# Attention stage of a two-layer kernel: query chunks outermost, softmax denominators summed on TensorE, reciprocals taken in place

## What was changed

- **Order.** The query chunk becomes outermost: n = (c, m, h). A step is one key block of one chunk, four tiles of 512 queries, two slots. `pr` holds eight steps. `acc` is one bank instead of two.
- **Denominators.** POOL adds only pairs of steps, one 128 x 2048 addition per four slots (`add_pair`), into two alternating buffers; PE multiplies each pair sum by the ones and accumulates four of them in the bank `den` (`denominators(k)`, between the two scores of every fourth slot). ACT copies `den` to `dnm` once per chunk; DVE inverts it in place, four times 128 columns, one in each of four slots (6 to 9 and 22 to 25); POOL multiplies (`divide`). The folds, the DRAM tensor and the loads back are gone, and so are DVE's additions.
- **Remainders.** `split` moves from DVE to POOL. SP stacks the fp16 rows as soon as ACT wrote them (16 of the 24 DMAs) and the remainders when POOL has them.
- **Maxima.** `mring` has three buffers; `mhi` is written from PSUM directly and `mlo` in one instruction from PSUM, without `mrow`.
- **Banks.** q, k, v and the transposed maxima share the single bank `wbank` instead of two of `wring`: a tile waits until the one before it has been read.
- **Output.** The attention output is stored per group and chunk (four DMAs of an area instead of one).

```diff
-            QK_AT = (DSLOT + 2, DSLOT + 10)
+            QK_AT = (NT + 3, NT + 11)
...
+            STEPS = NT * CH
+            SUMS = STEPS // 2
+            CSUMS = SUMS // CH
+            DEN_AT = 8
+            NUM_SLOT = (SLOTS // CH + 1, 1)
+            DEN_SLOT = (DEN_AT + 4 * (CSUMS - 1) + 1, DEN_AT + 4 * (SUMS - 1) + 1 - SLOTS)
+            RP = 4
+            Y_SUM = (6, 2)
+            QL_SUM = 3
...
                     def stack(j, odd, g):
-                        sp.wait_ge(s_hl, j * 4 + (2 * g + 2))
...
+                        sp.wait_ge(s_qke, qcount(j, g, QKN))
+                        for dst, r, src, t in ((qs2, 0, qkh, 0), (ks2, 0, qkh, 1), (qs2, 2, qkh, 0), (ks2, 1, qkh, 1),
+                                               (qs2, 1, qkl, 0), (ks2, 2, qkl, 1)):
+                            if src is qkl:
+                                sp.wait_ge(s_hl, j * 4 + (2 * g + t + 1))
+                            for h in range(HQ):
+                                sp.dma_start(dst[HD * r:HD * r + HD, odd, g, h, :], src[HD * h:HD * h + HD, t, :]
                                              ).then_inc(s_stk[g], 16)
...
+                    def add_pair(i, g, k):
+                        gp.wait_ge(s_e, i * (HG * EXN) + (E0 + g * EXN + (k + 1) * 2 * HQ))
+                        if k >= 2 or g or not isinstance(i, int) or i:
+                            gp.wait_ge(s_den, i * (HG * SUMS) + (g * SUMS + k - 1))
+                        gp.sem_inc(s_gate, 1)
+                        m = 2 * k % NT
+                        gp.tensor_tensor(psum[:, k % 2, :, :].rearrange("p h n -> p (h n)"),
+                                         pr[:, m, :, :].rearrange("p h n -> p (h n)"),
+                                         pr[:, m + 1, :, :].rearrange("p h n -> p (h n)"), ALU.add).then_inc(s_pa, 1)
...
+                            for k in range(SUMS):
+                                add_pair(i, g, k)
+                                if k == 1 and g == 0 and not last:
                                     gp.wait_ge(s_v, i * NT + NT)
                                     gp.sem_inc(s_gate, 1)
                                     normalise(i + 1)
+                                if k == Y_SUM[1] and not (first and g == 0):
+                                    divide(*before)
+                                if k == Y_SUM[0]:
+                                    divide(i, g, 0)
+                                if not last and k == QL_SUM:
+                                    for t in range(2):
+                                        split(i + 1, g, t)
...
+                    def weights_free(i, g, step):
+                        act.wait_ge(s_pv, i * (HG * STEPS) + (g * STEPS + step - NT + 2))
+                        if step % 2 == 0:
+                            act.wait_ge(s_pa, i * (HG * SUMS) + (g * SUMS + (step - NT) // 2 + 1))
...
-                        dve.tensor_copy(mhi[:, g, :], mrow[:, g, :]).then_inc(s_ms, 1)
+                        dve.tensor_scalar(mhi[:, g, :], wbank[0:HQ * NT, 0:P], 1.0 / MS, None,
+                                          ALU.mult).then_inc(s_ms, 1)
                         dve.wait_ge(s_ms, j * (2 * HG) + (2 * g + 1))
-                        dve.tensor_tensor(mlo[:, g, :], mrow[:, g, :], mhi[:, g, :], ALU.subtract).then_inc(s_ms, 1)
+                        dve.scalar_tensor_tensor(mlo[:, g, :], wbank[0:HQ * NT, 0:P], 1.0 / MS, mhi[:, g, :],
+                                                 ALU.mult, ALU.subtract).then_inc(s_ms, 1)
...
+                    def recip(i, g, c, part):
+                        dve.wait_ge(s_dn, i * (HG * CH) + (g * CH + c + 1))
+                        cols = slice(part * 512 // RP, (part + 1) * 512 // RP)
+                        dve.reciprocal(dnm[:, c, cols], dnm[:, c, cols]).then_inc(s_rc, 1)
...
+                                if 0 < slot - DEN_SLOT[0] <= RP:
+                                    recip(i, g, 0, slot - DEN_SLOT[0] - 1)
+                                if 0 < slot - DEN_SLOT[1] <= RP and not (first and g == 0):
+                                    recip(*before, slot - DEN_SLOT[1] - 1)
...
                     def v_tile(i, t):
-                        if t >= 2:
-                            pe.wait_ge(s_ve, i * NT + (t - 1))
...
+                        if t:
+                            pe.wait_ge(s_ve, i * NT + t)
...
-                        if n >= 2 or g or not isinstance(j, int) or j:
-                            pe.wait_ge(s_mf, mcount(j, g, n - 1))
-                        pe.matmul(mring[n % 2][:, :], qs2[0:96, odd, g, h, t * P:(t + 1) * P],
+                        if n >= 3:
+                            pe.wait_ge(s_mf, mcount(j, g, n - 2))
+                        elif n == 0 and (g or not isinstance(j, int) or j):
+                            pe.wait_ge(s_mf, mcount(j, g, 0))
+                        pe.matmul(mring[n % 3][:, :], qs2[0:96, odd, g, h, t * P:(t + 1) * P],
...
+                    def denominators(i, g, k):
+                        pe.wait_ge(s_pa, i * (HG * SUMS) + (g * SUMS + k + 1))
+                        if k % CSUMS == 0 and (g or k or not isinstance(i, int) or i):
+                            pe.wait_ge(s_dn, i * (HG * CH) + (g * CH + k // CSUMS))
+                        for h in range(HQ):
+                            mm = pe.matmul(den[HD * h:HD * h + HD, :], ones[:, :], psum[:, k % 2, h, :],
+                                           start=k % CSUMS == 0, stop=k % CSUMS == CSUMS - 1,
+                                           tile_position=(0, HD * h))
                         mm.then_inc(s_den, 1)
...
+                                pair(0)
                                 if g == 0:
                                     for t in share(slot, *V_AT, NT):
                                         v_tile(i, t)
...
+                                if slot % 4 == 0:
+                                    k = (slot - DEN_AT) // 4
+                                    if k >= 0:
+                                        denominators(i, g, k)
+                                    elif not (first and g == 0):
+                                        denominators(*before, k + SUMS)
+                                pair(1)
                                 if not last:
                                     for n in share(slot, *QK_AT, QKN):
                                         qk_tile(i + 1, g, n)
...
+                                if slot % 2:
+                                    if slot > 1:
+                                        weigh(i, g, slot // 2 - 1)
```

More of the change, by code:

```diff
@@ L372, in _ @@
                     over_areas(sp, body)
-                    fold_den(NA - 1, 1)
-                    spread_recip(NA - 1, 1)
-                    sp.wait_ge(s_yo, NA * HG * CH)
-                    store(ya_d, NA - 1, yo_all, s_out)
-                    sp.wait_ge(s_out, 16 * NA)
+                    store_out(NA - 1, 1, 1)
+                    for c in range(CH):
+                        sp.wait_ge(s_out[c], 16 * NA * HG)
                     sp.wait_ge(s_vout, 16 * HG * NA)
@@ L406, in body @@
                     def body(i, odd, first, last):
                         for g in range(HG):
-                            for m in range(1, NT):
-                                for h in range(HP):
-                                    add(i, g, m, h)
-                                if m == 1 and g == 0 and not last:
+                            before = (i, 0, 1) if g else (i - 1, 1, 1)
+                            for k in range(SUMS):
+                                add_pair(i, g, k)
+                                if k == 1 and g == 0 and not last:
@@ L414, in body @@
                                     normalise(i + 1)
+                                if k == Y_SUM[1] and not (first and g == 0):
[5 more added lines that the diff above has]
+                                        split(i + 1, g, t)
                     normalise(0)
+                    for g in range(HG):
+                        for t in range(2):
+                            split(0, g, t)
                     over_areas(gp, body)
+                    divide(NA - 1, 1, 1)
                 @block.scalar
@@ L597, in _ @@
                     over_areas(dve, body)
-                    recip(NA - 1, 1)
-                    divide(NA - 1, 1)
+                    for part in range(RP):
+                        recip(NA - 1, 1, 1, part)
                 @block.tensor
@@ L718, in body @@
                                         v_tile(i, t)
-                                if not (first and g == 0):
-                                    if slot == DSLOT:
-                                        denominators(*before, g and last)
+                                if slot % 4 == 0:
[5 more added lines that the diff above has]
+                                pair(1)
                                 if not last:
@@ L741, in _ @@
                     over_areas(pe, body)
```

(6 more changed lines are left out.)

311 lines of the change are left out of this document (113 added, 198 removed).

## The computation

```
x = x + layer0(groupnorm(x))
  q, k, v = batchnorm(conv1x1(x))
  attn = softmax(q^T k / sqrt(32))        # 1024 x 1024 per head and area
  out  = v attn^T
  y    = proj(out + batchnorm(conv7x7_depthwise(v)))
x = x + layer1(groupnorm(x))               # deformable 3x3 convolution
```

## Where the time went without the edit

| | us |
|---|---|
| median of 3 runs (lowest, highest) | 5312.63 (5306.08, 5320.89) |
| time of the profiled execution | 5317.18 |
| its span, first to last instruction | 5315.3 |
| busy PE / DVE / ACT / POOL over the span | 4278.5 / 3865.0 / 2382.3 / 3244.9 |
| mean granted PE clock | 0.916 of full |

### Profiler output for the unedited kernel

The page is one execution under the profiler, slowest core; times in us unless marked ns, Lnnn a source line. Parts: engine busy times, 40 slices in busy tenths (PEclk is TensorE's granted clock), DMA queues, the critical chain, the costliest instruction groups (busy, mean ns, idle before and its releaser), DMA issues. The chain is left out here.

```text
span 5315.3 us, 77363 instructions
## 1 busy us (share of the span) xinstructions
PE 4278.5 (80%) x18884; PEld 1786.1 (34%) x18884; DVE 3865.0 (73%) x6758; ACT 2382.3 (45%) x4441; POOL 3244.9 (61%) x1968
## 2 busy tenths in 40 slices
PE   1888888888888888888876999586888888888787
PEld 0222222222222222222215764233444444444443
DVE  5887878888878788888850028127888888888887
ACT  1355555555555555555540015324444444444444
POOL 0466766666666667666671211217777777777776
PEclk9799998998999989999888999798999999999999
DMA  4111111111111111111107658869999999999998
GB/s 157 40 47 42 41 45 53 55 36 49 40 50 57 37 45 45 45 57 43 36 20 302 248 226 300 227 166 368 382 380 372 373 384 374 378 360 381 368 379 323
DMA packets 309427, 974.58 MB, mean 183 GB/s; under 512 B 53025, under 2 KB 86433, under 8 KB 290513
## 3 DMA queue, kind: packets, MB, share of 16 engines
q0 software_dynamic: 165888, 604.05, 29.4%
q1 hardware_dynamic: 143184, 366.62, 20.8%
HBM read 814.17 MB, written 104.96 MB: 173 GB/s over the span
## 5 line engine op out<-in xcount | busy, mean ns | idle before, releaser
L403 POOL TENSOR_TENSOR psum<-psum,pr 128x1024 f32<-128x1024 f32 x576 | 1495.7, 2615 | 410.9 <-ACT pr L471 401.8
L515 DVE TENSOR_REDUCE nmx<-mring 128x1 f32<-128x512 f32 x2048 | 1305.3, 681 | 447.9 <-PE mring L647 439.9
L471 ACT ACTIVATE pr<-ering 128x512 f32<-128x512 f32 x2048 | 1150.9, 598 | 1009.7 <-PE ering L667 1003.5
L1369 POOL DMA_INDIRECT gat<-gather_table,idc x1152 | 1333.5, 1158 | 430.8 <-issue 347.2
L1485 PE MATMUL pac<-smt,wds 128*128 128x512 f32 x2304 | 1101.1, 623 | 25.9 <-ACT smt L1384 25.9
L647 PE MATMUL mring<-ks,qs 96*128 96x512 f16 x2048 | 870.9, 425 | 248.8 <-DVE nmx L515 240.6
L667 PE MATMUL ering<-qs,ks 98*128 98x512 f16 x2048 | 840.8, 419 | 157.7 <-DMA qs<-mlo 118.4
L1384 ACT COPY smt<-ptr 128x512 f32<-128x512 f32 x576 | 335.5, 582 | 832.5 <-PE ptr L1497 831.5
L1437 DVE SCALAR_TENSOR_TENSOR pbb<-gat,wtc,pa 128x256 f32<-128x256 f32 x1152 | 511.1, 480 | 260.8 <-ACT pa L1394 233.9
L1497 PE MATMUL ptr<-cst,sm 128*128 128x128 f32 x2304 | 372.2, 287 | 319.1 <-DVE sm L1451 318.2
L679 PE MATMUL acc<-pr,vt 128*32 128x512 f32 x4096 | 603.4, 664 | 0.0
(11 more groups left out here) (133 smaller groups left out, 2846.0 us busy)
## 6 DMA issues: line engine op xcount, KB each, us to landing
toep<-toe SPq DMA_DIRECT2D x32, 2048.0 KB, 7.5
gather_table<-pix SPq DMA_DIRECT2D x64, 512.0 KB, 8.4
va<-v_pixel_major SPq DMA_DIRECT2D x40, 512.0 KB, 13.9
gat<-gather_table,idc POOLq DMA_INDIRECT x1152, 6.4
xs<-xa SPq DMA_DIRECT2D x16, 1024.0 KB, 4.7
xin<-xa SPq DMA_DIRECT2D x16, 1024.0 KB, 4.9
qs<-qkh SPq DMA_DIRECT2D x256, 64.0 KB, 2.0
ks<-qkh SPq DMA_DIRECT2D x256, 64.0 KB, 2.0
```

The costliest lines, as they stand in the source:

```text
L403: gp.tensor_tensor(psum[:, g, h, :], pr[:, 0, h, :] if m == 1 else psum[:, g, h, :], pr[:, m % 2, h, :], ALU.add).then_inc(s_pa, 1)
L471: act.activation(pr[:, m % 2, h, c * 512:(c + 1) * 512], ering[n % 2][:, :], ACT.Exp).then_inc(s_e, 1)
L515: dve.tensor_reduce(nmx[:, g, n // CH, n % CH:n % CH + 1], mring[n % 2][:, :], AX.X, ALU.max, negate=True).then_inc(s_mf, 1)
L1369: gp.indirect_dma_start(gat[:, r, :, :].rearrange("p q c -> p (q c)"), None, tab, bass.IndirectOffsetOnAxis(ap=idc[:, e, u:u + 1], axis=0) ...
```

## Timing with the edit

New time over old: 0.9485, so faster.

The changed kernel takes 5046.32 us (median of 4 runs, 5036.28 to 5049.05) where the kernel before takes 5316.76 beside it (5306.08 to 5321.13): a ratio of 0.9485 with a 95% interval of 0.9467 to 0.9504. Forecast was 5055. The profiled execution took 5046.74 us with a span of 5044.6, and its mean granted clock is 0.956 where it was 0.916.

The account below looks back on a forecast made before the run. DVE's long instructions and what PE loses behind them were taken as the bound. Gains of 237 us (15 areas x 15.8), 7 and 15, less 5, make 254 off 5317.2; forecast 5055, range of 8 in 10 4965 to 5215.

Parts of the forecast that it names:

- The area: One attention area, load of x to load of x: 148.0 us forecast, 15.8 less than 163.8.
- holds that I couldn't list: PE holds below 0.16 us, in no idle column: 1.5 us added per group, ten of them.
- Its hold: PE held in slots 6 to 9 and 22 to 25, where DVE adds a reciprocal: 1.4 us per group.
- The v bank: Group 0: v tiles wait in the single bank until DVE adds the previous shift; 3.8 us.
- The turn: Group to group: the last four slots need 6.5 us of PE and ACT, 1.4 over PE's work.
- the 0.5 at pair 4: POOL's fourth pair sum, behind both remainders, holds PE some 0.5 us per group.
- The two terms for exponentials: PE holds per group: 1.75 us in seven short slots, 1.0 for an exponential behind a q/k evacuation.
- The wait disappears: First score of the next group no longer waits for the maximum rows, 3.69 us before.
- The clock did not stay at 0.92: Rival: PE's clock stays near 0.92, 10 x 15.5 = 155 us lost, time 5210; chance 0.18.
- POOL was not late: Rival: pair sums or remainders late, PE waits at ones, 4 us per group, time 5180; chance 0.14.
- The reciprocal does not wait for POOL: Rival: each quarter-row reciprocal loses 1.9 us beside POOL, 15 us per group, time 5520; chance 0.08.
- The rule weighed: Skill's rule of elementwise work on VectorE: remainders on DVE would save 15 us, time 5040; forecast kept 5055.

Follow-up runs that it names:

- e10: The changed kernel with v's shift after the slot's first reduction, all 16 areas written out, and reciprocals of 64 columns in eight slots: 4896.13 us, ratio 0.9230.
- e5: The changed kernel with DVE adding the shift of a v tile after the slot's first reduction, not after all: 4960.62 us, ratio 0.9338.
- e8: The changed kernel with four unused DVE additions of 256 columns at each of seven places per group: 5689.04 us, ratio 1.0710.
- e3: The changed kernel with mrow put back, so that mhi and mlo read SBUF: 5049.17 us, ratio 0.9515.
- e2: The changed kernel with two mring buffers instead of three: 5127.41 us, ratio 0.9648.
- e1: The changed kernel with the remainders (split) on DVE again, in slots 17 and 19: 5087.18 us, ratio 0.9579.
- e7: The changed kernel with every multiplication by ones issued twice: 5264.76 us, ratio 0.9908.

## Afterwards

### Why the prediction was right

**The area.** Forecast 148.0, measured 147.9, but not by the sum as it stood. In the area from 1063.09 to 1208.49 (last `weigh` of one group to that of the next, 1140.77 between them) group 0 takes 77.7 us and group 1 67.7: my 77.6 and 67.4 without the 1.5 per group for holds that I couldn't list. Those 3.0 were too much, and the loop's turn, 2.1 in the mean over the seven areas (147.9 less 145.8), was missing. There is a slip as well: PE's work of 59.1 us in group 1 should be 58.5 by its own terms (50.7 for half an area without v and ones, and 7.8), and so 65.4 for 66.0 in group 0. Put right, the sum would have given 146.8; and the holds that PE really had, 9.2 us in group 1, are 1 more than the 8.25 that I listed. That the area came out within 0.1 us is luck: the errors cancel. Without the slip the forecast would have been some 18 us lower, with the same mechanism.

**The terms.** The reciprocal at 0.94, interpolated between 0.34 and 1.75, took 0.942 in the median of 256. Ones at 0.98 with 0.09 for the change of weights: 1.00 from their start to the next score and 0.09 more ahead of them (1142.30 to 1143.30, and 0.31 for the tile before, in the kernel after). Its hold was charged 1.4 per group; e10 gives back 1.65. The v bank was charged 3.8 and cost 4.15 (e5). The turn was charged 1.4 over PE's work; its rows give (0.74 - 0.22) up to 1205.29, (1.08 - 0.44) up to 1207.69 and (0.50 - 0.22) inside the 0.88 us of the last two scores, 1.4 together. Pair sums took 4.53 for 4.7; `denominators` waited on POOL once, 2.7 us, so the 0.5 at pair 4 was not there. The two terms for exponentials, 1.75 and 1.0, have no experiment of their own. DVE was busy 98 us, under the 110 named.

**The wait at the turn.** "The wait disappears" held for the maximum rows. Of its two reasons the missing addition counts (e8), while `mhi` and `mlo` from PSUM were worth 2.9 us in all (e3). What the step missed is what stood behind them: the loop's instruction wait, which the transfer had covered in the kernel before (PE waited for the maximum rows 3.9 to 4.0 us at the loop's turns, 666 to 1649 us, and 3.5 at the other turns between areas), and which now costs 4.8 us at six turns, 29 in all.

**Edges.** The last group was to gain 15; its tail shrank by 16.4. The start was to lose 5; the first maximum tile comes 9.9 us later (139.3 for 129.4) and the first score 1.5 (181.9 for 180.4), as the third buffer gave most of the rest back: with two (e2) the first score comes at 187.7.

**The sum.** 254 us were forecast, 244 of them in the scores; scores 250.1, tail 16.4 and start -1.5 give 265.0, and the stages behind another 5.7, by which the span is 270.7 shorter. Those 5.7 come from no part of the change that I know of. How the 250.1 divide is shown in part: the third buffer is worth 83.4 (e2), the splitting from PSUM 2.9 (e3), the remainders on POOL nothing that can be told from noise (e1). What the missing additions, the new order and the higher clock gave one by one, no run separates; e8 shows only that additions beside pair sums bring back both waits.

**The rivals.** The clock did not stay at 0.92: it is 1.00 inside an area and, from 200 us to the last score, falls only behind the loop's wait; in e10, which has no loop, it is 1.00 over that whole stretch. (What the Trainium skill, TensorE: Matmul & The Clock Gate, A second HAM failure mode, says of cycling through banks did not come about: `v_tile` and `qk_tile` go through one bank, `max_unit` through three, at 1.00.) POOL was not late. The reciprocal does not wait for POOL: its largest of 256 is 0.953 us. The rival took its price from `mhi`, which does wait, though it has one input in SBUF as the reciprocal has. So the number of inputs alone does not decide; what does is not shown, and the fold's 0.335 to 0.354 had been the right row.

**The rule weighed.** e1's scores are 1.4 us longer than those of the kernel after: the remainders cost nothing on POOL and would have saved nothing on DVE, as no pair sum but one was late. By the Trainium skill's rule (GPSIMD Engine Reference, Engine selection), as the prediction worked it out, e1 should have been 15 us faster; the measurement decides against it here, although each remainder does take 2.13 us on POOL and 1.22 on DVE, not far from the factor of two that the page gives.

### What to carry to other kernels

Where the engine on the path has no slack, sum its work by pitches and then look at every place where a buffer runs out: a long instruction of a helper costs by its length at that place and by its order in the queue, so halving it or moving it behind the first of two urgent ones can be worth more than removing work (e5 and the eighths of e10 took 127 us off the scores, half of what the whole change had). Before a wait is removed, ask what else waits at the same place under its cover. And compare kernels by the stage that was changed, as an untouched stage here moved by 30 us.

### What was not expected

- An addition of DVE with both inputs in SBUF lasts until POOL's instruction under way is over: 0.42 us alone, up to 4.79 beside a pair sum of 4.52. A longer instruction on POOL can hold it longer.
- In the kernel after, the turn of the loop costs PE 2.7 to 3.7 us, plus a stretch at clock 0.50 (1212 to 1218 us), as nothing else is waited for there; in e7 it costs 5.6 to 5.9.
- A reciprocal costs 0.54 us for 64 columns, 0.94 for 128 and 3.34 for 512, beside POOL as well as alone.
